# A decoder layer with routed experts: x turned by DMA instead of TensorE in the last stage

### What is the reference?

```python
x, token_ids, ctx = inputs            # x (4, 512, 512) f32
x = x + attn(layernorm(x))            # gated linear scan over the sequence, four 512x512 projections
x = x + experts4(layernorm(x))        # each token goes to one of 4 experts, by its token id
x = x + ffn(layernorm(x))

def ffn(hidden_states):               # 2048 tokens, 8 experts, top 2; fc1_w, fc2_w (8, 512, 512)
    x = hidden_states.reshape(-1, 512)
    probs = softmax(x @ gate_w)
    gate_score, gate_idx = top_k(probs, 2)
    gate_score = gate_score / sum(gate_score)
    combine = einsum('tk,tke->te', gate_score, one_hot(gate_idx)) * alpha
    h = gelu(einsum('th,ehi->eti', x, fc1_w) + fc1_b, approximate=False)
    y = einsum('eti,eih->eth', h, fc2_w) + fc2_b
    return einsum('eth,te->th', y, combine)
```

### What was edited?

The rows of a block are split as they lie, before they are turned: ScalarE writes the high f16 part of the 128 gathered rows, VectorE the low part, into one of two buffers in SBUF (x3_split, 128 x 1024 f16). SyncE then issues one DMA transpose of that buffer, from SBUF to SBUF (8 pieces of 128x128), into one of two buffers of x3_T, from which TensorE takes its operands. The four transposes of x leave TensorE. ScalarE and VectorE split the rows of block j+2 in step j instead of block j+1, GpSimd gathers block j+3 instead of j+2, and a gather's buffer is free once its rows are split.

```diff
     raw14 = nc.alloc_sbuf_tensor_at("raw14", [P, C, D], f32, offset=top[c3])
-    xgT = at(c3, "x3_T", [P, 2, C * P], f16)
     hb = at(c3, "hidden3_pre", [P, D], f32)
     hg = at(c3, "hidden3", [P, D], f32)
     hgT = at(c3, "hidden3_T", [P, 2, C * P], f16)
     yb = at(c3, "y_rows", [P, 2, D], f32)
+    SPLITS = top[c3]
+    xs = nc.alloc_sbuf_tensor_at("x3_split", [P, 2, 2, D], f16, offset=SPLITS)
+    xgT = nc.alloc_sbuf_tensor_at("x3_T", [P, 2, 2 * C, P], f16, offset=SPLITS + 4096)
...
+        def one_half(split, k):
+            return split[:, k, :, :].rearrange("p h n -> p (h n)")
...
+            def turn_x3(j, k):
+                sp.wait_ge(xs_lo, j + 1)
+                wait(sp, z3_done, j - 1)
+                sp.dma_start_transpose(xgT[:, k, :, :], one_half(xs, k)).then_inc(xgT_in[k], 16)
+            for j in range(NB3):
+                turn_x3(j, j % 2)
...
-                wait(pool, xt3_done, j - 3)
+                wait(pool, xs_lo, j - 3)
...
             gather3(0, 0)
             gather3(1, 1)
+            gather3(2, 2)
             def step3(j, k):
                 static = isinstance(j, int)
-                if not static or j + 2 < NB3:
-                    gather3(j + 2, (k + 2) % 4)
+                if not static or j + 3 < NB3:
+                    gather3(j + 3, (k + 3) % 4)
...
-                    last = three(dst[:, :], left[:, 0, c * P:(c + 1) * P], left[:, 1, c * P:(c + 1) * P],
+                    last = three(dst[:, :], left(0, c), left(1, c),
...
-            def turn_in3(j):
-                if isinstance(j, int):
-                    pe.wait_ge(xg_in[j % 4], 16 * (j // 4 + 1))
-                    src = xg[:, j % 4, :]
-                wait(pe, xgT_lo, j)
-                turn4(ps_xt, src, xt3_done)
             def step3(j, k):
                 static = isinstance(j, int)
                 if not static or j < NB3:
                     exp_in = expert_of(eb3, eb3_done, j, E3)
-                    pe.wait_ge(xgT_lo, j + 1)
+                    kk = k % 2
+                    pe.wait_ge(xgT_in[kk], 16 * (j // 2 + 1) if static else 8 * (j - kk) + 16)
                     wait(pe, hb_done, j)
                     if static and j == 0:
                         pe.wait_ge(w_lo, E3)
-                    expert3(ps_h, xgT, 0, exp_in).then_inc(z3_done, 1)
-                if not static or j + 1 < NB3:
-                    kk = (k + 1) % 4
-                    pe.wait_ge(xg_in[kk], 16 * ((j + 1) // 4 + 1) if static else 4 * (j + 1 - kk) + 16)
-                    wait(pe, xgT_lo, j + 1)
-                    turn4(ps_xt, xg[:, kk, :], xt3_done)
+                    expert3(ps_h, lambda h, c: xgT[:, kk, h * C + c, :], 0, exp_in).then_inc(z3_done, 1)
                 if not static or 1 <= j:
                     exp_out = expert_of(eb3, eb3_done, j - 1, E3)
                     pe.wait_ge(hgT_lo, j)
@@ -797,13 +800,12 @@
                     if static and j == 1:
                         pe.wait_ge(w_lo, 2 * E3 - 3)
                         pe.wait_ge(w_lo_pool, 3)
-                    expert3(ps_o, hgT, E3, exp_out).then_inc(y3_done, 1)
+                    expert3(ps_o, lambda h, c: hgT[:, h, c * P:(c + 1) * P], E3, exp_out).then_inc(y3_done, 1)
                 if not static or j < NB3:
                     pe.wait_ge(hg_done, j + 1)
                     wait(pe, hgT_lo, j)
                     turn4(ps_ht, hg, ht3_done)
-            turn_in3(0)
...
-            def turn_in3(j):
-                act.wait_ge(xt3_done, j + 1)
-                wait(act, z3_done, j)
-                act.activation(xgT[:, 0, :], ps_xt[:, :], ACT.Copy, scale=X_SCALE).then_inc(xgT_hi, 1)
-            def step3(j):
+            def high_x3(j, k):
+                act.wait_ge(xg_in[k], 16 * (j // 4 + 1) if isinstance(j, int) else 4 * (j - k) + 16)
+                if not isinstance(j, int) or j >= 2:
+                    act.wait_ge(xgT_in[k % 2], 16 * (j // 2) if isinstance(j, int) else 8 * (j - k % 2))
+                act.activation(xs[:, k % 2, 0, :], xg[:, k, :], ACT.Copy, scale=X_SCALE).then_inc(xs_hi, 1)
+            def step3(j, k):
                 static = isinstance(j, int)
                 if not static or j < NB3:
                     act.wait_ge(hb_done, j + 1)
                     wait(act, ht3_done, j)
                     act.activation(hg[:, :], hb[:, :], ACT.Gelu).then_inc(hg_done, 1)
-                if not static or j + 1 < NB3:
-                    turn_in3(j + 1)
+                if not static or j + 2 < NB3:
+                    high_x3(j + 2, (k + 2) % 4)
                 if not static or j < NB3:
                     act.wait_ge(ht3_done, j + 1)
                     wait(act, y3_done, j)
                     act.activation(hgT[:, 0, :], ps_ht[:, :], ACT.Copy, scale=h_scale).then_inc(hgT_hi, 1)
-            turn_in3(0)
-            step3(0)
-            with act.Fori(1, NB3 - 1) as j:
-                step3(j)
-            step3(NB3 - 1)
+            high_x3(0, 0)
+            high_x3(1, 1)
+            for j in range(4):
+                step3(j, j)
+            with act.Fori(4, 36, 4) as j:
+                for k in range(4):
+                    step3(j + k, k)
+            for j in range(36, NB3):
+                step3(j, j % 4)
...
-            def low_x3(j):
-                dve.wait_ge(xgT_hi, j + 1)
-                dve.scalar_tensor_tensor(xgT[:, 1, :], ps_xt[:, :], X_SCALE, xgT[:, 0, :],
-                                         ALU.mult, ALU.subtract).then_inc(xgT_lo, 1)
+            def low_x3(j, k):
+                dve.wait_ge(xs_hi, j + 1)
+                dve.scalar_tensor_tensor(xs[:, k % 2, 1, :], xg[:, k, :], X_SCALE, xs[:, k % 2, 0, :],
+                                         ALU.mult, ALU.subtract).then_inc(xs_lo, 1)
             def step3(j, k):
                 static = isinstance(j, int)
@@ -1448,8 +1456,8 @@
                         dve.wait_ge(bias_in, 32)
                     dve.scalar_tensor_tensor(hb[:, :], ps_h[:, :], undo[:, 0:1], one(bias1[:, ds(exp_in, 1), :]),
                                              ALU.mult, ALU.add).then_inc(hb_done, 1)
-                if not static or j + 1 < NB3:
-                    low_x3(j + 1)
+                if not static or j + 2 < NB3:
+                    low_x3(j + 2, (k + 2) % 4)
                 if not static or j >= 1:
                     exp_out = expert_of(j - 1)
                     dve.wait_ge(y3_done, j)
@@ -1463,7 +1471,8 @@
                     dve.scalar_tensor_tensor(hgT[:, 1, :], ps_ht[:, :], h_scale, hgT[:, 0, :],
                                              ALU.mult, ALU.subtract).then_inc(hgT_lo, 1)
-            low_x3(0)
+            low_x3(0, 0)
+            low_x3(1, 1)
```

More of the change, by code:

```diff
@@ L88, in decoder_layer @@
     row2 = at(d, "row_of_slot2", [P, NB2 + 3], i32)
-    row3 = at(d, "row_of_slot3", [P, NB3 + 2], i32)
+    row3 = at(d, "row_of_slot3", [P, NB3 + 3], i32)
     w3 = at(d, "weight_of_slot3", [P, NB3], f32)
@@ L253, in decoder_layer @@
         idx3_set = sem("idx3_set"); idx3_out_set = sem("idx3_out_set")
-        xt3_done = sem("xt3_done"); xgT_hi = sem("xgT_hi"); xgT_lo = sem("xgT_lo")
+        xs_hi = sem("xs_hi"); xs_lo = sem("xs_lo"); xgT_in = [sem("xgT_in0"), sem("xgT_in1")]
         z3_done = sem("z3_done"); hb_done = sem("hb_done"); hg_done = sem("hg_done"); ht3_done = sem("ht3_done")
```

### What does the profiler show before the change?

The page is one execution under the profiler, slowest core; times in us unless marked ns, Lnnn a source line. Parts: engine busy times, 40 slices in busy tenths (PEclk is TensorE's granted clock), DMA queues, the critical chain, the costliest instruction groups (busy, mean ns, idle before and its releaser), DMA issues.

```text
span 738.1 us, 11515 instructions
## 1 busy us (share of the span) xinstructions
PE 620.2 (84%) x3103; PEld 433.3 (59%) x3104; DVE 441.1 (60%) x761; ACT 277.8 (38%) x403; POOL 252.9 (34%) x338
## 2 busy tenths in 40 slices
PE   2998999999993899888889702499999999999981
PEld 2777877888882677676778601255545545545540
DVE  6885466574554466777777299555555555555550
ACT  4554774542430235455444540322222222222220
POOL 1000000000002156557556462334444444444431
PEclk9999999999997899999999855699999999999997
DMA  8495982303113224555544480234444445554432
GB/s 300 147 339 178 388 287 94 133 0 118 52 58 99 72 87 152 181 179 170 212 159 143 143 334 22 57 56 77 82 82 80 84 82 85 85 85 85 84 59 28
DMA packets 42841, 95.27 MB, mean 129 GB/s; under 512 B 4416, under 2 KB 4416, under 8 KB 42560
## 3 DMA queue, kind: packets, MB, share of 16 engines
q0 software_dynamic: 13296, 35.40, 22.1%
q1 hardware_dynamic: 23184, 46.98, 18.4%
q10 hardware_dynamic: 6336, 12.58, 4.7%
HBM read 69.78 MB, written 25.17 MB: 129 GB/s over the span
## 4 chain that ended last, share of the span: by engine, by line
PE 51%; DVE 11%; issue 10%; POOL 9%; ACT 7%; DMA 4%; ACTq 1%; POOLq 0%; DVEq 0%
PE bank L561 15%; PE bank L562 14%; PE bank L563 14%; PE bank L701 5%; ACT attn_raw L832 3%; POOL x_rows L435 2%; POOL out_rows L456 2%; DMA out_rows<-y_rows,rows_to_scatter 2%; POOL rstd L446 2%; DMA out_rows<-x_rows,rows_to_scatter 1%; POOL x_rows_dram L463 1%; PE bank L576 1%; DMA x_rows<-x_rows_dram,rows_to_gather 1%; PE bank L723 1%; DVE scan_state L1057 1%
## 5 line engine op out<-in xcount | busy, mean ns | idle before, releaser
L528 POOL DMA_INDIRECT out_rows<-y_rows,rows_to_scatter x39 | 62.4, 1600 | 112.8 <-DVE y_rows L1460 84.0
L561 PE MATMUL bank<-x_norm_T,attn_w 128*128 128x512 f32 x192 | 77.7, 405 | 2.2 <-issue 2.2
L563 PE MATMUL bank<-x_norm_T,attn_w 128*128 128x512 f32 x192 | 76.0, 396 | 0.0
L562 PE MATMUL bank<-x_norm_T,attn_w 128*128 128x512 f32 x192 | 75.9, 395 | 0.0
L980 ACT ACTIVATE hidden<-hidden_pre 128x512 f32<-128x512 f32 x39 | 24.5, 629 | 112.6 <-DVE hidden_pre L1449 112.6
L561 PE MATMUL bank<-expert_w,hidden_T 128*128 x156 | 59.4, 381 | 5.5 <-issue 2.8
L561 PE MATMUL bank<-expert_w,x_T 128*128 x156 | 59.9, 384 | 2.3 <-DVE x_T L1437 2.3
L562 PE MATMUL bank<-expert_w,x_T 128*128 x156 | 59.9, 384 | 0.0
L563 PE MATMUL bank<-expert_w,x_T 128*128 x156 | 59.7, 383 | 0.0
L562 PE MATMUL bank<-expert_w,hidden_T 128*128 x156 | 59.1, 379 | 0.0
L563 PE MATMUL bank<-expert_w,hidden_T 128*128 x156 | 59.1, 379 | 0.0
(11 more groups left out here) (225 smaller groups left out, 1473.2 us busy)
## 6 DMA issues: line engine op xcount, KB each, us to landing
attn_raw<-in_expert_w ACTq DMA_DIRECT2D x12, 1024.0 KB, 8.9
ctx_stage<-in_expert_w SPq DMA_DIRECT2D x8, 1024.0 KB, 5.3
raw_even<-in_expert_w SPq DMA_DIRECT2D x6, 1024.0 KB, 5.4
ctx_stage<-in_ctxT SPq DMA_DIRECT2D x4, 1024.0 KB, 5.3
attn_raw<-in_expert_w SPq DMA_DIRECT2D x4, 1024.0 KB, 8.9
x_residual<-in_x SPq DMA_DIRECT2D x4, 1024.0 KB, 7.7
x_rows_dram<-x_residual SPq DMA_DIRECT2D x16, 256.0 KB, 2.2
fc_bias_rows<-in_fc_b SPq DMA_DIRECT2D x2, 2048.0 KB, 12.0
```

What stands on the lines that cost most here:

```text
L528: pool.indirect_dma_start(out=out, out_offset=bass.IndirectOffsetOnAxis(ap=idx_out[:, k:k + 1], axis=0), in_=yb[:, k % 2, :], in_offset=No ...
L561: pe.matmul(dst, lhs_lo, rhs[0], start=(n == 0), stop=False)
L562: pe.matmul(dst, lhs_hi, rhs[0], start=False, stop=False)
L563: return pe.matmul(dst, lhs_hi, rhs[1], start=False, stop=last)
```

### What were the times without the change?

| what | value |
|---|---|
| median of 3 runs | 736.53 us (735.99 to 740.61) |
| span of the profiled execution | 738.1 us |
| TensorE busy (matmul) | 620.2 us, 84% |
| VectorE busy | 441.1 us, 60% |
| ScalarE busy | 277.8 us, 38% |
| GpSimd busy | 252.9 us, 34% |
| packets of the GpSimd DMA queue (q0) | 13296, 35.40 MB, 22.1% of 16 engines |
| packets of the SyncE DMA queue (q1) | 23184, 46.98 MB, 18.4% of 16 engines |

### What was expected?

TensorE was taken to bound the last stage, busy 39.2 of 40 us. The sum was 736.5 - 19 (38 blocks) + 4 (head) = 721; it predicted 720 us, range 709 to 764.

### Did it help?

New time over old: 1.0166, so slower.

The changed kernel takes 750.68 us (745.59 to 754.85, 4 runs) against 738.33 us (735.99 to 740.61, 4 runs) for the kernel before: 1.0166 times as long, 95% interval 1.0118 to 1.0213. It is slower by about 12 us; 720 was forecast. The profiled execution has a span of 748.3 us.

A forecast was written before the change was run, and what follows sets the result against it.

The forecast's parts named there:

- four transposes leave TensorE and give back about 0.5 us a block: Last stage, TensorE: a block falls from 6.28 to about 5.78 us without its four transposes; 38 blocks give 19 us.
- -19 + 4: Whole kernel: 19 us saved over 38 blocks, 4 us added once at the stage's head, from 736.5 to 721 us.
- the head of the stage costs 4 to 5 us once: Start of the last stage: the new transfer's latency isn't hidden there and costs 4 to 5 us once.
- the 6.2 us left for it: Between split of block j+2 and its first layer: 6.2 us for issue, transfer and landing; transpose estimated at 5 us.
- The slower side: Shared DMA engines: transpose lands after 8.5 us, 6.9 us a block, about 764 us; slower by over 1% had chance 0.3.
- nothing else changes: Last stage: VectorE and ScalarE keep their number of passes; the 2.7 us from first layer to split stays unchanged.
- the gather's 3.7 us: Gather of x rows, issue to landing: 3.7 us, used with the scatter's 4.9 to estimate the transpose at 5 us.

### Why was the prediction wrong?

The kernel got slower, from 738.3 to 750.7 us, because the DMA transposes make both transfers of a block come late: the gather of x, which the split waits for, and the transpose itself, which TensorE waits for. Either wait alone holds the block above 6 us (6.26 with the first taken away, 6.43 with the second, 6.29 before the change), so the two have to be taken away together, as these runs show (each against the kernel before, in its own comparison):

| what runs | time, us | ratio |
|---|---|---|
| the change | 750.7 | 1.017 |
| the change, gather one block earlier still | 741.5 | 1.004 |
| the change, TensorE not waiting for the transposes | 742.8 | 1.009 |
| both of these, with every transpose still made | 721.6 | 0.982 |
| the change, a plain copy of the same bytes instead of the transpose | 724.0 | 0.984 |
| the kernel before, with transposes added that no compute engine waits for | 749.1 | 1.015 |

Point by point:

- That four transposes leave TensorE and give back about 0.5 us a block, 19 us in all: right in kind, somewhat high. From the first scatter to the last a block took 6.29 us before, 5.93 with both waits gone and 5.87 with the plain copy, so 0.36 to 0.42 us came back, 14 to 16 us. The forecast of 15 us less for the whole (-19 + 4) is close to the 15 us that the kernel with both waits gone gained (736.35 to 721.57), but partly by luck: TensorE waits for no transpose there at the head either, so the 4 us aren't in it.
- That the head of the stage costs 4 to 5 us once: a little high. From the first gather's issue to the first matmul on x_T are 471.17 - 464.99 = 6.2 us before and 471.04 - 461.77 = 9.3 after, 3.1 us more.
- That the transpose lands about 5 us after its issue and so fits the 6.2 us left for it: this step failed, though the median is 4.5 us. It ranges from 3.0 to 8.1 us, and a block whose transfer takes 8 us isn't made up by one of 3. From 500 to 700 us TensorE waited for it 12 times in 30 blocks, 13.8 us in all. The slower side had been put down as a constant latency of 8.5 us, not as a spread around 4.5.
- That nothing else changes: this step failed too. The sum took the gather's 3.7 us as given and asked only whether the new transfer was in time. Which of the two failures cost more isn't settled: taking away the wait for the gather alone gave back 0.013 of the time, the wait for the transpose alone 0.007, and the intervals of the two ratios overlap. A transpose took 30.2% x 200 us / 30 = 2.0 us of all 16 DMA engines, on top of 3.05 for gather and scatter (48.8% x 200 / 32), so the DMA share went from 0.49 to 0.79 and the gather from at most 3.8 to up to 8.5 us. From 500 to 700 us ScalarE, which splits the gathered rows, waited for it 14 times, 27.1 us in all, and by VectorE's order of work, in which hidden_T stands behind that split, a late gather reaches TensorE too (it waited 7.6 us for hidden_T). The same number of transposes beside the old kernel, unused, cost 11 us.
- That the gather runs one block further ahead was given no term, and deserved none: its rows are used one block earlier too. The loop from a gather through the split, y_rows and the scatter to the next gather but one still spans two blocks. It takes 6.5 us and the gather, so it exceeds two blocks of 5.9 as soon as the gather takes 5.3 us. With the gather issued one block earlier still, the loop spans a third block, and ScalarE no longer waited for the gather at all.

How late transfers meet isn't settled. The profiles show shares and landings; they don't show which packets of the gather stand behind which of the transpose. Smaller transposes or another moment of issue weren't tried, nor was the wait of each scatter for the landing of the one before it taken away, which passes delays on too: with both other waits gone GpSimd stood 55.8 of 200 us in it, while TensorE was busy 194 us. Nor does a run show what makes the transpose cost 2.0 us of the engines where the plain copy of the same 256 KB costs 0.76; it moves them in 1,056 packets (31,680 / 30) instead of 144 (4,752 / 33), and that goes along with it.

"DMAs initiated by the scalar, sync or gpsimd engine will ultimately run on the same 16 DMA engines and interleave with each other", says the Trainium skill (DMA: Bandwidth & Descriptors, Issuing engines are not separate DMA queues). By that, moving the transposes to SyncE's own queue shields the gather from nothing; the trace agrees, with 3.8 us at most for the gather without transposes, 8.5 with them in the changed kernel, and 7.9 beside transposes that no compute engine waited for.

### What carries over to other kernels?

When work moves to the DMA engines, add up their time per block by kind of transfer, and ask what the new load does to the transfers that were there, not only whether the new one is in time; beside the transposes, at shares from 0.66 to 0.79, the gather's longest landing was about twice its median, and the longest decides where something waits. Count a prefetch distance from issue to first use, in the order in which each engine works, and look for the loop that leads from a landing back to the next issue: here one more block of lead was given and used up in the same change. And where two waits lie side by side, take both away in one run, since here, by the ratios, each alone gave back 5 to 9 us (0.007 and 0.013 of 738) and both together 26 (1.017 less 0.982).

### What did the runs show of the hardware?

- A DMA transpose from SBUF to SBUF of 128 x 1024 f16 occupied the 16 DMA engines for 2.0 us in the changed kernel and for 1.4 to 2.1 us over the kernels here, with different work beside it (1.4 where transposes were added to the kernel before: 20.9% x 200 / 29.5; 2.1 with the gather 4 blocks ahead: 33.7% x 200 / 31.9; the counts are packets over 1,056). The plain copy of the same bytes took 0.76 us, so the factor is 1.9 to 2.8. The Trainium skill (Advanced Engine Details and Errata, X-Bar Transpose (TRN2)) states that "TRN2 transpose DMAs are as fast as regular DMAs"; on these traces they are not, by that factor in engine time, and the measurement decides. The shortest landings are closer: 3.0 us against 2.6 for the copy.
- At a DMA share of 0.76 to 0.87 the gather and the transpose landed anywhere from 3 to 8.7 us after issue, while the scatter's median stayed at 4.8 to 4.9 us in every kernel. The kind of transfer counts beside the share: at 0.62 with plain copies the gather took 5.5 us at most, at 0.66 with transposes 7.9.
